# Maxima, scores and values in another order on TensorE in a head attention step

## What was changed

Each tile's instructions on TensorE come in another order. Before: score 0, maximum, score 1, first half of the values, maximum, scores 2 and 3, second half. After: maximum, scores 0 and 1, maximum, first half, scores 2 and 3, second half. The functions called, their waits and their sizes stay.

```diff
                     for tile in range(NT):
-                        for h in range(G):
-                            score_tile(b, u, tile, h, last)
-                            if h % 2 == 1:
-                                if tile > 0:
-                                    values(b, unit, u, tile - 1, h // 2)
-                                elif not (first and u == 0):
-                                    values(b, unit - 1, u - 1, NT - 1, h // 2)
-                            if h < 2:
-                                i = 2 * tile + h
-                                ahead, s = 1 + (i + LEAD) // TILES, (i + LEAD) % TILES
-                                if not (last and u + ahead >= UNITS):
-                                    max_pair(b + (u + ahead) // UNITS, unit + ahead, u + ahead, s)
+                        def ahead_max(h):
+                            i = 2 * tile + h
+                            ahead, s = 1 + (i + LEAD) // TILES, (i + LEAD) % TILES
+                            if not (last and u + ahead >= UNITS):
+                                max_pair(b + (u + ahead) // UNITS, unit + ahead, u + ahead, s)
+
+                        def values_before(half):
+                            if tile > 0:
+                                values(b, unit, u, tile - 1, half)
+                            elif not (first and u == 0):
+                                values(b, unit - 1, u - 1, NT - 1, half)
+
+                        ahead_max(0)
+                        score_tile(b, u, tile, 0, last)
+                        score_tile(b, u, tile, 1, last)
+                        ahead_max(1)
+                        values_before(0)
+                        score_tile(b, u, tile, 2, last)
+                        score_tile(b, u, tile, 3, last)
+                        values_before(1)
```

## The computation

```python
def body(carry, kv):
    out, m, l = carry
    K_blk, V_blk = kv
    scores = jnp.einsum('bhqd,bhkd->bhqk', Q, K_blk) * SCALE
    M_ij = scores.max(axis=-1, keepdims=True)
    m_new = jnp.maximum(m, M_ij)
    corr = jnp.exp(m - m_new)
    exp_scores = jnp.exp(scores - m_new)
    chunk_sum = exp_scores.sum(axis=-1, keepdims=True)
    l_new = chunk_sum * corr + chunk_sum
    out_new = out * corr + jnp.einsum('bhqk,bhkd->bhqd', exp_scores, V_blk)
    return ((out_new, m_new, l_new), None)
```

## Where the time went without the edit

| | |
|---|---|
| median of 3 runs | 2706.08 us (2705.48 to 2713.85) |
| profiled execution, its own time | 2708.02 us |
| its span | 2706.2 us |
| TensorE matmul busy | 2480.5 us, 92% |
| VectorE busy | 1828.6 us, 68% |
| ScalarE busy | 1562.1 us, 58% |

### One profiled run, no edit

One profiled execution on the slowest core, in us unless ns is written; L12 is line 12 of the kernel. 1 busy time (PEld: TensorE's weight loads), 2 busy tenths in 40 slices (PEclk: granted clock), 3 DMA queues, 4 the chain that ended last, 5 costly groups with the idle time before them and its releaser, 6 DMA issues. The chain is left out here.

```text
span 2706.2 us, 43634 instructions
## 1 busy us (share of the span) xinstructions
PE 2480.5 (92%) x17032; PEld 1205.1 (45%) x17032; DVE 1828.6 (68%) x3016; ACT 1562.1 (58%) x2929; POOL 296.3 (11%) x449
## 2 busy tenths in 40 slices
PE   5999999999999999999999699999999978976776
PEld 2333333333333333333333245545554556754555
DVE  5788888888888888888898123223223247766776
ACT  1677777777787777787777422222322224433553
POOL 0100100101001001011000001011001000013341
PEclk6799999999999999999999699999999989997998
DMA  6121211301212113012110100000000000000001
GB/s 172 45 81 47 85 37 31 101 22 47 85 45 87 38 31 101 22 47 85 38 24 6 53 24 12 24 24 24 12 24 1 0 1 1 1 1 0 17 16 32
DMA packets 54285, 104.31 MB, mean 39 GB/s; under 512 B 8208, under 2 KB 29872, under 8 KB 51888
## 3 DMA queue, kind: packets, MB, share of 16 engines
q1 hardware_dynamic: 54080, 101.52, 13.2%
HBM read 56.90 MB, written 43.55 MB: 37 GB/s over the span
## 5 line engine op out<-in xcount | busy, mean ns | idle before, releaser
L420 ACT ACTIVATE prob<-bank 128x512 f32<-128x512 f32 x2048 | 1104.1, 595 | 290.8 <-PE bank L491 290.2
L324 DVE TENSOR_REDUCE blk_max<-max_ps 128x2 f32<-128x1024 f32 x512 | 627.0, 1225 | 173.5 <-PE max_ps L481 164.6
L504 PE MATMUL bank<-prob,v_pad 128*32 128x256 f32 x8192 | 665.6, 397 | 35.5 <-DVE oT L344 34.7
L481 PE MATMUL max_ps<-k_stack,q_stack 34*128 34x512 f32 x2048 | 633.8, 483 | 22.4 <-DMA q_stack<-z_scr 12.6
L491 PE MATMUL bank<-q_stack,k_stack 34*128 34x512 f32 x2048 | 625.8, 434 | 16.7
L327 DVE TENSOR_REDUCE blk_max<-max_ps 128x16 f32<-128x1024 f32 x512 | 623.5, 1218 | 9.6 <-PE max_ps L481 5.2
L491 PEld LDWEIGHTS bank<-q_stack,k_stack 34*128 34x128 f32 x2048 | 281.7, 188 | 267.5 <-ACT prob L420 150.1
L481 PEld LDWEIGHTS max_ps<-k_stack,q_stack 34*128 34x128 f32 x2048 | 244.2, 188 | 244.4 <-issue 218.5
L504 PEld LDWEIGHTS bank<-prob,v_pad 128*32 128x32 f32 x8192 | 162.4, 108 | 385.0 <-ACT prob L420 163.4
L726 DVE SCALAR_TENSOR_TENSOR gated<-ring,w_s,silu 128x512 f32<-128x512 f32 x64 | 48.1, 751 | 353.7 <-ACT silu L783 262.6
L773 ACT ACTIVATE hid<-ring,w_g 128x512 f32<-128x512 f32 x128 | 88.0, 687 | 302.7 <-PE ring L840 302.5
(11 more groups left out here) (177 smaller groups left out, 2121.1 us busy)
## 6 DMA issues: line engine op xcount, KB each, us to landing
q_stack<-q_scr SPq DMA_DIRECT2D x64, 256.0 KB
k_stack<-k_scr SPq DMA_DIRECT2D x64, 256.0 KB
q_scr<-X SPq DMA_DIRECT2D x7, 2048.0 KB, 6.9
k_scr<-X SPq DMA_DIRECT2D x14, 1024.0 KB, 10.7
X<-in_xT SPq DMA_DIRECT2D x8, 512.0 KB, 4.8
o_scr<-oT SPq DMA_DIRECT2D x256, 16.0 KB
inv<-r_scr SPq DMA_DIRECT2D x16, 256.0 KB, 3.3
o_in<-o_scr SPq DMA_DIRECT2D x16, 256.0 KB, 3.8
```

Source lines behind the costliest of these rows:

```text
L324: dve.tensor_reduce(blk_max[:, u % 2, heads, q, 0], max_ps[half][:, :].rearrange("p (e k) -> p e k", e=2), AX_X, ALU.max).then_inc(max_tak ...
L420: act.activation(prob[:, tile % 2, h, :], ring[bank_of(("s", tile * G + h))][:, :], ACT.Exp, scale=SCALE0).then_inc(exp_done, 1)
L481: mm = pe.matmul(max_ps[half][:, e * CH:(e + 1) * CH], q_st[g][rows, pair, q0:q0 + P], k_st[g][rows, pair, half * CH:(half + 1) * CH], sta ...
L504: mm = pe.matmul(acc[32 * h:32 * h + 32, cols], v_pad[g % 2][:, tile, h, :], prob[:, tile % 2, h, cols], start=(tile == 0 and half == 0), ...
```

## On the chip

Run time went down by 1.1%.

The changed kernel took 2681.88 us (median of 4 runs, 2668.18 to 2692.57), the kernel before 2708.16 us on the same chips: 0.9891 of the time, 95% interval 0.9865 to 0.9917. That is faster by 26 us; 61 us were forecast.

The account below looks back on a forecast made before the run. TensorE paces attention with VectorE close behind (88% busy), capping the gain at about 170 us. Two thirds or more of 1.9 us, less 0.4, nets about 1 us in each of 64 steps: 61 us, hence 2,645 us, range 2,598 to 2,692.

Parts of the forecast that it names:

- the right sign: Whole kernel: faster, given 0.85, against 0.06 for within 0.3% and 0.09 for slower.
- The wrong step: First score of a tile waits 0.60 us for ScalarE; the maximum fills it; 0.44 us lost, three times per step.
- the 1.9 us of waits: Per eight-tile step: first-score waits plus the edge's wait for VectorE's copy; two thirds or more was to go.
- the sooner scores: Scores two and three come directly behind the values, so ScalarE gets them about 0.3 us sooner.
- The term against: Second maximum waits for VectorE to empty its bank, 0.1 us per tile, giving back some 0.4 us per step.
- the place at the edge: At the step's edge values wait 0.57 us for VectorE's copy; the second maximum fills part of it.
- the largest term: The first score's wait for ScalarE to free its bank: 0.44 us lost, three times per step.
- The forecast of slower: Second maximum holds up values and scores 0.4 us in 512 tiles, 205 against 120 us; near 2,790 us; chance 0.09.

## Looking back

### Why the forecast had the right sign and too large a size

**What made the kernel faster.** The gain is 26 us, 2708.16 to 2681.88, and it comes from the edge between two steps (a step is one unit of eight tiles; a tile is measured from one first half of the values to the next). At the edge the values wait for VectorE to copy the accumulator out, and VectorE copies only after both reductions of the tile. In the old order the first reduction began 0.11 us after the values' first half, in the new one 0.35 us ahead of it, so the copy and the values behind it come 0.46 us sooner: the tile at the edge fell from 3.11 to 2.65 us. With VectorE's reductions cut to half it fell to 2.47 us, the length of an unhindered tile, so it is VectorE that makes it long. A step without projections fell by just that, from 22.29 to 21.82 us on average. In the two profiled executions the copies lie 29 us closer together from the first to the last: 25 us in the 62 intervals ahead of the last one, and 4 us in the last one, where the granted clock fell to 0.50 before the change and stayed at 1.00 after it.

**Neither move does it alone.** With only the first maximum moved ahead a step took 22.17 us; with only the second one moved, 22.29 us, where 0.24 us saved at the edge were lost again in a later tile, whose second maximum waited for the buffer that VectorE was still reading. Only with both does VectorE get its pair early enough.

**The wrong step: the wait of the first score.** The forecast took 0.44 us off three tiles of each step, those behind an unused place in the ring of PSUM banks, because a ready maximum stood behind a first score that waited 0.60 us for ScalarE. Two thirds or more of the 1.9 us of waits was to go; 0.47 us went, and nothing of it from the three tiles: they took 2.90 us before and 2.90 after. The wait was real but did not set the tile's length. The row of the next score in the same trace showed it: score 1 stood waiting as well, 0.19 us, for the exponential of score 3 of the tile before. Filling the first wait uncovers the second; with the first maximum alone ahead, score 0 no longer waits, score 1 waits 0.30 us, and the tile is still 2.90 us.

**Why the sooner scores did not help either.** What sets these three tiles is a chain: the values' first half, scores 2 and 3 behind it, the exponential of score 3, then score 1 of the next tile, which needs that bank, and the values behind score 1. The forecast had scores 2 and 3 reach ScalarE 0.3 us sooner, which is right in kind: they start 0.57 us after the values' first half, against 0.91 before, and the exponential of score 3 ends 2.18 us after it, against 2.42. That should have shortened the chain by 0.24 us. But the change puts the second maximum between score 1 and the values, and from the end of that exponential to the values it is now 0.71 us, against 0.48. The two cancel: 2.42 + 0.48 and 2.18 + 0.71 are both 2.9 us. With VectorE's reductions cut to half, so that it held nothing up, the changed order kept its tiles at 2.90 us, and with the second maximum ahead of score 1 they fell to 2.67 us, the step from 21.65 to 20.91. The Trainium skill, "PSUM — Partial Sum Buffer", section "Engine vs sequencer instructions", states that matmuls on TensorE start and complete in program order. The trace agrees: the values came 0.66 us behind the released score 1 (763.04 to 763.70), with the second maximum between them.

**Where the long tiles come from.** The scores take turns in a ring of three PSUM banks. The order of turns gives three places to projections, and most steps do not use them. A single place passed over leaves the two scores behind it with the bank used two scores earlier instead of three. With the three places put side by side a step fell from 21.82 to 20.78 us, and the kernel took 2628.62 us in one run, beside 2706.7 of the kernel before. That 1.04 us per step is about what the forecast had hoped for from the order alone.

**The term against: the second maximum waits for VectorE.** The forecast gave back 0.4 us per step for it. In the changed kernel's steps without projections it cost nothing that can be seen: unhindered tiles are 2.46 to 2.49 us, against 2.47 before. It shows in one step of each batch but the first, in which VectorE also works out the softmax's denominators (two more instructions, 0.28 and 0.95 us). There the second maximum holds TensorE up:

```profile
304.51 0.51 PE L481 MATMUL max_ps<-k_stack,q_stack 34*128 34x512 f32 x2 [0.45 <-DVE blk_max L327]
```

In that step the tile grew from 2.47 to 3.19 us and the one behind it fell from 3.88 to 3.53; all seven steps of this kind gained 0.1 us instead of 0.46. VectorE was a limit close by in the other steps too: with the second maximum ahead of score 1 and full reductions it waited 0.18 us for VectorE, one formerly unhindered tile grew to 2.73 us, and the step came to 21.67 instead of the 21.1 that the chain alone would give.

**The sum.** Forecast: 1.9 us of waits, of which two thirds or more go, less 0.4, so 1 us in each of 64 steps. Measured: 0.46 from the edge, 0 from the three tiles, and for VectorE's buffer 0 in most steps and some 0.36 against in seven; 64 times 0.46 less 7 times 0.36 is 27 us, and 26 were measured. The sign and the place at the edge were right, the largest term was not. The forecast of slower, by 0.4 us in every tile, did not come about.

### What to carry to other kernels

A wait in front of an instruction is worth what the next waiter on the same engine leaves of it: before filling it, look for the next instruction in order that waits for the same engine, and follow the loop (here values, scores, two exponentials, the next tile's score, values) to its end. What is put between the last wait of the loop and the instruction that closes it lengthens the loop; put ahead of that wait it costs nothing as long as its own buffer is free (2.90 against 2.67 us here, with VectorE out of the way). In a ring of buffers with optional places, an unused place that is passed over cost a buffer's worth of lead here; count the distance in places actually used.

### What the runs showed of the hardware that was not expected

The granted clock stood at 0.50 for long stretches in which TensorE was recorded busy all the time. With the reductions halved in the changed order it was half from 18 to 329 us, whereas the changed kernel itself reached the full clock at 100 us. Busy time by stretch of the kernel with halved reductions (the third number from the end is the clock):

```profile
110.00:200.00 90.00, 90.00 (x484) 31.99 (x480) 28.65 (x44) 44.62 (x82) 6.19 (x9) 0.50 0.23 74
200.00:330.00 130.00, 130.00 (x714) 49.73 (x718) 43.93 (x69) 64.66 (x120) 3.86 (x14) 0.50 0.05 12
340.00:400.00 60.00, 60.00 (x532) 24.59 (x532) 31.65 (x54) 50.28 (x93) 11.36 (x15) 1.00 0.11 26
```

With only the second maximum moved ahead, the clock fell in the middle of the stage, which the trace of no other order shows; TensorE had been recorded busy for 97% of the 36 us ahead of the fall:

```profile
649.00:684.90 35.90, 34.73 (x298) 13.77 (x298) 30.62 (x31) 27.92 (x53) 5.61 (x6) 1.00 0.16 37
684.90:801.00 116.10, 116.10 (x628) 44.04 (x622) 62.07 (x61) 56.77 (x104) 7.37 (x15) 0.50 0.15 49
```

0.50 is 1.2 GHz and 1.00 is 2.4 GHz; at the lower level a step took 35.66 us against 22.29. All four executions of this order took 2899.6 us or more, at a mean granted clock of 0.82 to 0.88, so it is not one odd execution, but why this order alone loses the clock stays open: no run here isolates it. The Trainium skill, "TensorE: Matmul & The Clock Gate", section "What's actually happening", states that the throttled state is the default and that activity of the engine releases it. The recorded busy share is no sign of that release here: from 200 to 329 us TensorE was recorded busy in full, and the clock stayed at 0.50.
